# Shifted scores on four row tiles, score banks read once by ScalarE, output projection one step later, and new orders on all engines

## The edit

The shifted scores are issued for both score tensors together: the mask products alternate between them, and each of the six products of high and low parts goes to four row tiles in a row instead of two. ScalarE takes the exponential of a score tensor once, and makes the f16 part from the f32 part in SBUF; a new semaphore `exp_read` tells TensorE that the bank may be written. The output projection of a group is done two steps after its scores instead of one, in bank 1 or 2 by turns; keys go to bank 1 and queries and layernorm transposes to bank 2 (before: keys to bank 2, the others to bank 1). The second layernorm of a group follows three to four steps after its scores instead of two. The orders of the work within a step are:

The core of the diff:

```diff
                 if p == 0:
-                    wait(pe, k_copied, g)
+                    wait(pe, q_copied, g)
+                    wait(pe, h2_added, g - 4)
...
+                    wait(pe, h2_added, g - 3)
                 else:
                     pe.wait_ge(ln_low_ready, groups(g + 2))
-                project(g, w_k_high, w_k_low, 2, k_done, part)
...
-                for b in range(2):
-                    for s in range(4):
+                for s in range(4):
+                    for b in range(2):
                         at = (b * 4 + s) * ROWS
                         for j in range(2):
                             tile = slice(TILE * j, TILE * (j + 1))
                             pe.matmul(scores[b][:, j, s * ROWS:(s + 1) * ROWS],
                                       aux_keys_wide[tile, at:at + WIDE], aux_bf[tile, :],
                                       start=(s == 0), stop=False, skip_group_check=True)
-                    for half in range(HALVES):
-                        for k, (ks, qs) in enumerate(products):
+                for half in range(HALVES):
+                    for k, (ks, qs) in enumerate(products):
+                        for b in range(2):
                             for j in range(2):
                                 r = 32 * (2 * b + j)
                                 mm = pe.matmul(heads_of(b, j, half, n),
                                                ks[r:r + 32, half, p, 0:n], qs[r:r + 32, p, half, :, :],
                                                start=False, stop=(half == 1 and k == 2), skip_group_check=True)
-                    mm.then_inc(shifted_done, 1)
+                            if half == 1 and k == 2:
+                                mm.then_inc(shifted_done, 1)
...
-                wait(pe, q_copied, groups(g + 3))
+                if g % 2:
+                    wait(pe, q_copied, groups(g + 5))
+                else:
+                    wait(pe, k_copied, groups(g + 4))
+                wait(pe, h2_added, g)
                 products = [(attn_high, w_proj_high), (attn_high, w_proj_low), (attn_low, w_proj_high)]
                 for k, (xs, ws) in enumerate(products):
                     for c in range(HALVES):
-                        mm = pe.matmul(bank[1][0:n, 0:DIM], xs[:, c, 0:n], ws[:, c, :],
...
+            def plain_scores(g, p, b):
+
+                n = rows_of(g)
+                if b == 0:
+                    pe.wait_ge(q_plain_ready, g + 1)
+                    pe.wait_ge(k_parity_ready, g + 1)
+                elif isinstance(g, int) and g == 1:
+                    pe.wait_ge(k_copied, 2)
+                    keep_busy(bank[1], AWAIT_EXP)
+                wait(pe, exp_read, 2 * g - 1 + b)
+                for j in range(2):
+                    tile = slice(TILE * j, TILE * (j + 1))
+                    pe.matmul(scores[b][0:n, j, 0:4 * ROWS], plain_queries[tile, 0:n],
+                              plain_keys[tile, :, :], start=True, stop=False, skip_group_check=True)
+                for half in range(HALVES):
                     for j in range(2):
-                        tile = slice(TILE * j, TILE * (j + 1))
-                        pe.matmul(scores[b][0:n, j, 0:4 * ROWS], plain_queries[tile, 0:n],
-                                  plain_keys[tile, :, :], start=True, stop=False, skip_group_check=True)
-                    for half in range(HALVES):
-                        for j in range(2):
-                            r = 32 * (2 * b + j)
-                            mm = pe.matmul(heads_of(b, j, half, n),
-                                           q_plain[r:r + 32, half, p, 0:n], k_parity[r:r + 32, p, half, :, :],
-                                           start=False, stop=(half == 1), skip_group_check=True)
-                    mm.then_inc(scores_done, 1)
...
-            def exponentials(g):
-
+            def exponentials(g, b):
+
+                n = rows_of(g)
+                act.wait_ge(shifted_done, 2 * g + 1 + b)
+                wait(act, probs_low_ready, 2 * g - 1 + b)
+                act.activation(probs[0:n, b * 8:(b + 1) * 8, 0:n].rearrange("p (j s) t -> p j s t", j=2),
+                               scores[b][0:n, :, 0:4 * ROWS].rearrange("p j (s t) -> p j s t", s=4)[:, :, :, 0:n],
+                               ACT.Exp).then_inc(exp_read, 1)
+
+            def round_probs(g, b):
                 n = rows_of(g)
                 if isinstance(g, int) and g == 0:
                     act.wait_ge(probs_zeroed, 4)
-                for b in range(2):
-                    act.wait_ge(shifted_done, 2 * g + 1 + b)
-                    wait(act, probs_low_ready, 2 * g - 1 + b)
-                    wait(act, pv_done, 2 * g - 1 + b)
-                    for dst in (probs[0:n, b * 8:(b + 1) * 8, :], slots_of(probs_high, b, n)):
-                        ins = act.activation(dst[:, :, 0:n].rearrange("p (j s) t -> p j s t", j=2),
-                                             scores[b][0:n, :, 0:4 * ROWS].rearrange("p j (s t) -> p j s t", s=4)[:, :, :, 0:n], ACT.Exp)
-                    ins.then_inc(exp_done, 1)
-                    if g % 2 == 0 and g + 2 + b < GROUPS:
-                        layernorm(g + 2 + b, b)
+                act.wait_ge(exp_read, 2 * g + 1 + b)
+                wait(act, pv_done, 2 * g - 1 + b)
+                act.activation(slots_of(probs_high, b, n), probs[0:n, b * 8:(b + 1) * 8, 0:n], ACT.Copy).then_inc(exp_done, 1)
...
+            inverse_deviation(GROUPS - 1, SECOND, aggr2_done, eps2_added, rstd2_ready)
...
+            second_layernorm(GROUPS - 2)
+            second_statistics(GROUPS - 1)
+            second_layernorm(GROUPS - 1)
```

More of the change, by code:

```diff
@@ L343, in turn_layernorms @@
             def turn_layernorms(g):
-                wait(pe, h2_added, g - 2)
+                pe.wait_ge(h_added, groups(g + 2))
                 pe.wait_ge(ln_ready, g + 2)
@@ L534, in keep_busy @@
+                for half in range(HALVES):
+                    for j in range(2):
+                        r = 32 * (2 * b + j)
+                        mm = pe.matmul(heads_of(b, j, half, n),
+                                       q_plain[r:r + 32, half, p, 0:n], k_parity[r:r + 32, p, half, :, :],
+                                       start=False, stop=(half == 1), skip_group_check=True)
+                mm.then_inc(scores_done, 1)
             def keep_busy(out_bank, count):
@@ L549, in step @@
                     if tail and i < GROUPS:
-                        pe.wait_ge(k_copied, GROUPS)
+                        pe.wait_ge(q_copied, GROUPS)
+                        pe.wait_ge(h2_added, i - 2)
                         keep_busy(bank[2], AWAIT_PROBS)
[L552 to L556, removed]
                     if runs(i, 0):
                         turn_max(i)
+                    if runs(i, -1):
+                        weighted_values(i - 1, 1 - p, PV_FIRST)
                     if runs(i, 3):
                         patches(i + 3, 1)
-                else:
[L562 to L565, removed]
+                    if runs(i, -1):
+                        if tail:
+                            pe.wait_ge(h2_added, i - 2)
+                            keep_busy(bank[1 if p else 2], AWAIT_LOW_PROBS)
+                        weighted_values(i - 1, 1 - p, PV_SECOND)
+                    if runs(i, 0):
+                        shifted_scores(i, q)
+                    if runs(i, -2):
+                        output_projection(i - 2)
+                    if runs(i, 1):
+                        plain_scores(i + 1, 1 - p, 0)
+                    if tail and i <= GROUPS:
+                        pe.wait_ge(h2_added, i - 2)
+                        keep_busy(bank[1 if p else 2], AWAIT_DIVIDE)
+                    if runs(i, -1):
+                        turn_attention(i - 1)
+                    if runs(i, 1):
+                        values(i + 1, 1 - p)
+                    if runs(i, 1):
+                        plain_scores(i + 1, 1 - p, 1)
+                    if isinstance(i, int) and i == -2:
+                        pe.wait_ge(consts_loaded, 32)
+                        keep_busy(scores[1][:, 0, :], AWAIT_LAYERNORM)
+                    if runs(i, 2):
+                        turn_layernorms(i + 2)
+                else:
                     if isinstance(i, int) and i == -1:
@@ L578, in step @@
                     if runs(i, 1):
                         queries(i + 1)
[L580 to L598, removed]
+                    if runs(i, -1):
+                        if tail:
+                            pe.wait_ge(h2_added, i - 2)
+                            keep_busy(bank[1 if p else 2], AWAIT_LOW_PROBS)
+                        weighted_values(i - 1, 1 - p, PV_SECOND)
+                    if isinstance(i, int) and i == -1:
+                        turn_masks()
+                        pe.wait_ge(masks_ready, 2)
@@ L693, in copy_queries @@
                 wait(act, scores_done, 2 * g)
```

(155 more changed lines are left out.)

88 lines of the change are left out of this document (20 added, 68 removed).

## What the kernel has to compute

```python
h = einsum(patches, W_tok) + b + pos                  # (64, 36, 256)
h = concat([cls_tok, h], axis=1)                      # (64, 37, 256)
x = layernorm(h)
k, q, v = [(x @ W.T).heads(16) * 256**-0.5 for W in (W_key, W_query, W_value)]
scores = where(causal, q @ k.T * 16**-0.5, -inf)
h = h + (softmax(scores) @ v) @ W_proj.T * 256**-0.5
y = layernorm(h)
h = h + (fp8(y) @ fp8(W_ffn).T * scales + bias)       # fp8 scale from the largest |y| of all rows
```

## The kernel as it stood

| | |
|---|---|
| time of three runs, median | 316.35 us |
| profiled execution, its own time | 316.63 us |
| its span in the trace | 314.5 us |
| TensorE busy over the span (PE) | 278.4 us, 89% |
| VectorE (DVE) | 242.8 us, 77% |
| GpSimd (POOL) | 198.0 us, 63% |
| ScalarE (ACT) | 185.4 us, 59% |
| granted TensorE clock, 60 to 270 us / from 280 us | 1.00 / 0.50 of full speed |

### Its profile

One profiled execution on the slowest core, in us unless ns is written; L12 is line 12 of the kernel. 1 busy time (PEld: TensorE's weight loads), 2 busy tenths in 40 slices (PEclk: granted clock), 3 DMA queues, 4 the chain that ended last, 5 costly groups with the idle time before them and its releaser, 6 DMA issues.

```text
span 314.5 us, 8115 instructions
## 1 busy us (share of the span) xinstructions
PE 278.4 (89%) x3095; PEld 222.9 (71%) x3095; DVE 242.8 (77%) x590; ACT 185.4 (59%) x326; POOL 198.0 (63%) x264
## 2 busy tenths in 40 slices
PE   7689999999999999999999999999999999436773
PEld 4568688779778778787887897797787767324442
DVE  3348677879888889788888888797887866667882
ACT  4337764773684575576557647736834752079972
POOL 4444967977976976986887779779666765100000
PEclk9799999999999999999999999999999999955555
DMA  7702030030020020110200300300000000002332
GB/s 241 229 19 87 0 91 3 2 89 0 2 90 2 6 83 3 46 45 2 75 16 0 90 2 1 89 2 2 3 1 2 2 0 2 1 3 58 87 89 77
DMA packets 8068, 12.91 MB, mean 41 GB/s; under 512 B 1600, under 2 KB 4318, under 8 KB 8030
## 3 DMA queue, kind: packets, MB, share of 16 engines
q1 hardware_dynamic: 8030, 12.39, 13.8%
HBM read 9.97 MB, written 2.42 MB: 39 GB/s over the span
## 4 chain that ended last, share of the span: by engine, by line
PE 37%; ACT 24%; issue 21%; DVE 4%; ACTq 0%; POOL 0%; POOLq 0%; DVEq 0%
PE bank L376 13%; ACT probs_high L734 6%; ACT probs L734 5%; PE scores L522 4%; PE bank L505 3%; PE scores L491 3%; PE bank L413 3%; PE scores L527 3%; ACT ln L675 2%; ACT ln_high L688 2%; ACT x_high L669 2%; ACT q_full L700 2%; PE bank L537 2%; ACT ffn_t L796 2%; DVE y_fp L1251 1%
## 5 line engine op out<-in xcount | busy, mean ns | idle before, releaser
L916 POOL TENSOR_TENSOR probs_low<-probs,probs_high 111x888 f16<-111x888 f32 (+1 forms) x44 | 79.6, 1830 | 12.0 <-ACT probs_high L734 12.0
L1034 DVE TENSOR_REDUCE row_max<-scores 111x8 f32<-111x888 f32 (+1 forms) x44 | 46.0, 1046 | 4.8 <-PE scores L527 4.5
L734 ACT ACTIVATE probs<-scores 111x888 f32<-111x888 f32 (+1 forms) x44 | 39.7, 903 | 10.3 <-PE scores L491 10.3
L734 ACT ACTIVATE probs_high<-scores 111x888 f16<-111x888 f32 (+1 forms) x44 | 39.9, 906 | 0.0
L877 POOL TENSOR_TENSOR var_eps<-mean_var,eps_col 111x1 f32<-111x1 f32 (+1 forms) x44 | 8.9, 203 | 46.2 <-DVE mean_var L999 23.3
L376 PE MATMUL bank<-w_tok_high,x_high 128*111 128x256 f32 (+1 forms) x120 | 35.3, 294 | 0.5 <-DVE h L991 0.5
L376 PE MATMUL bank<-w_tok_high,x_low 128*111 128x256 f32 (+1 forms) x120 | 33.5, 280 | 0.0
L376 PE MATMUL bank<-w_tok_low,x_high 128*111 128x256 f32 (+1 forms) x120 | 33.5, 279 | 0.0
L894 POOL TENSOR_TENSOR x_low<-x_sb,x_high 128x666 fp32r<-128x666 f32 (+1 forms) x20 | 31.3, 1567 | 2.7 <-ACT x_high L669 2.7
L1067 DVE TENSOR_REDUCE weighted<-bank 111x68 f32<-111x204 f32 (+1 forms) x88 | 27.4, 361 | 5.7 <-PE bank L413 5.6
L721 ACT ACTIVATE attn_high<-bank 128x222 fp32r<-128x222 f32 (+1 forms) x22 | 7.7, 348 | 36.6 <-PE bank L460 36.6
(11 more groups left out here) (149 smaller groups left out, 812.0 us busy)
## 6 DMA issues: line engine op xcount, KB each, us to landing
x_sb<-x_groups SPq DMA_DIRECT2D x22, 333.0 KB, 3.0
out<-h SPq DMA_DIRECT2D x10, 192.0 KB
w_tok_sb<-w_tok SPq DMA_DIRECT2D x2, 384.0 KB, 4.1
out<-h SPq DMA_DIRECT2D x10, 30.0 KB
w_k_sb<-w_k SPq DMA_DIRECT2D x1, 256.0 KB, 7.7
w_q_sb<-w_q SPq DMA_DIRECT2D x1, 256.0 KB, 7.9
w_v_sb<-w_v SPq DMA_DIRECT2D x1, 256.0 KB, 7.9
w_ffn_sb<-w_ffn SPq DMA_DIRECT2D x1, 256.0 KB, 5.4
```

The lines of the kernel that those rows point to most:

```text
L734: ins = act.activation(dst[:, :, 0:n].rearrange("p (j s) t -> p j s t", j=2), scores[b][0:n, :, 0:4 * ROWS].rearrange("p j (s t) -> p j s ...
L916: pool.tensor_tensor(slots_of(probs_low, b, n), probs[0:n, part, 0:n], slots_of(probs_high, b, n), ALU.subtract).then_inc(probs_low_ready, 1)
L1034: dve.tensor_reduce(row_max[0:n, :, 4 * b:4 * (b + 1)], scores[b][0:n, :, 0:4 * ROWS].rearrange("p j (s t) -> p j s t", s=4)[:, :, :, 0:n] ...
```

## Timing with the edit

New time over old: 1.0386, so slower.

The kernel with the change takes 328.69 us (median of four runs, 328.46 to 329.29) beside 316.4 us before. The ratio is 1.0386, with a 95% interval of 1.0357 to 1.0415: slower by 12.3 us. The forecast was 308 us, in 300 to 317.

The account below looks back on a forecast made before the run. The prediction took TensorE to bound the stretch, busy 197.96 of 205 us between 60 and 265 us. It summed 316.4 - 13 (scores) - 5 (bank wait) + 8 (new waits) + 2 (tail) = 308 us, range 300 to 317.

Parts of the forecast that it names:

- The faster scores: TensorE's shifted scores: four row tiles make twelve pairs six quads, 0.8 us less a group, taken as 0.6, 13 us over 22 groups.
- the 0.60 that the sum had kept: TensorE's shifted scores: the first 0.60 us of a group's expected 1.40 us, with mask products at 0.30 us per bank.
- may mostly go: TensorE's wait before L522, 5.7 us in all: mostly gone, as ScalarE frees a bank after 0.9 us instead of 1.8.
- Waits that replace the old ones cost perhaps 8 us: New waits after the reordering, put at perhaps 8 us added to the kernel's time.
- GpSimd's later low parts: GpSimd's low parts, 1.88 us each, start up to 1.5 us later because both exponentials now precede the first rounding.
- VectorE's sum of busy time: VectorE busy 9.0 of about 10.1 us a group, said to leave little slack for its new order.
- About 2 us into the tail: Kernel end: projection and second layernorm a step later add about 2 us of serial small operations.
- The strongest way to the other side: Quads gain nothing as weight loads serialize; later low parts stall weighted values 0.3 us a group: 320 us; slower, chance 0.15.

## Review

### Why the prediction was wrong

The prediction gave the faster shifted scores 13 us, a vanished wait for the score banks 5 us, new waits 8 us against it, a longer end 2 us against it, nothing for TensorE's clock, and came to 308 us, faster than the 316.4 us before. The kernel took 328.7 us, slower by 12.3.

**The main cause** is idle time that the new orders of TensorE and VectorE opened, and the fall of TensorE's clock behind it. To the full change one or both of two edits were made. With VectorE's weights work put back in front of the row maxima the kernel took 318.6 us, with the idle time before the keys filled by useless matmuls 321.2 us, and with both 312.1 us: the two together gave back 16.6 us, more than the whole loss of 12.3 us.

**The faster scores** were right in kind and too small in size. The prediction worked out 0.8 us a group and took 0.6, in doubt whether four weight loads would hold the products up. They did not: the scores of a group went from 2.21 to 1.30 us, 0.9 us, or 20 us over 22 groups. The four products went at the rate of two, and the mask products took 0.49 us instead of the 0.60 that the sum had kept. Yet this gain was not had by itself: with the four tiles as the only change to the kernel before it took 335.8 us; TensorE then waited 27.2 us for the score banks instead of 6.7, and its clock was low for 3.4 us in every period. With each bank also read only once the wait fell to 8.2 us and the time only to 334.1.

**The wait for the score banks, which "may mostly go"**, went in part: 3.1 us of 6.7 are left over the whole span, 3.6 us gained instead of 5.

**"Waits that replace the old ones cost perhaps 8 us"** is the step that failed. With the other terms as measured (20 us for the scores, 3.6 for the banks, 5.2 for the longer end) the sum would be 298 us, so by difference waits and clock cost about 31 us instead of 8. That is an estimate, as the terms of a pipeline need not add up; 16.6 us of it are what the two edits gave back. The prediction priced waits by their own length and left out the clock. It also looked for them at GpSimd's later low parts, and at VectorE's sum of busy time instead of what VectorE's operations would run beside. Two waits did the damage.

The first: VectorE's work on the fp8 weights was moved from in front of both row maxima to between them, where GpSimd is making the low parts. Three of its operations, each of 128x512 elements, of 0.47, 0.43 and 0.42 us took 3.12, 1.69 and 3.16 us, and TensorE waited 3.62 and 1.65 us for the maximum behind them. The Trainium skill, "SBUF — State Buffer", section "Who interferes with whom", states that VectorE in its two-port modes, which `tensor_scalar` can enter, and GpSimd take a shared pair of ports for a whole instruction each, and that the one which issues later is fully blocked. The trace agrees: the slow operations end 0.3 us after GpSimd's, and moved to where GpSimd has only operations on one column under way they take 0.47, 0.43 and 0.42 us again. The weights work between 37 and 90 us and the clock's fall behind it made 52.2 us, at a granted clock of 0.87, out of two periods that take 42.4 us, at 1.00, with it put back.

The second: before, the weighted values stood between the layernorm transposes and the keys, and hid ScalarE's copy of the transposes. Now the keys follow directly, and TensorE is idle 0.88 us in every period (two steps), 0.3 us more just before. That is 1.2 us of 22. But in three of the seven periods from 90 to 245 us the clock then went to 1.2 GHz for about 3.4 us: it is 0.96 and 0.70 in the 5 us slices from 110 to 120 us. These three periods take 22.8 to 23.5 us, the other four 21.3 to 21.9, and a period before took 22.2. Filling the gap with useless matmuls shortens nothing, and still gave 7.5 us back, 4.8 of them in these seven periods, where the clock then stays at 2.4 GHz throughout. The Trainium skill, "TensorE: Matmul & The Clock Gate", section "A second HAM failure mode: psum-queue depth-cycling", describes a kernel whose TensorE idles briefly between groups of matmuls often enough that the clock moves back and forth. The full change agrees, with gaps of 0.30 and 0.88 us.

**"About 2 us into the tail"** was too small. From the start of the last layernorm transposes (245.1 us, before 238.2 us) to the end the kernel takes 5.2 us more. Of these, 2.4 us come before VectorE's last sum of weighted values; the clock falls once more there (0.77 and 0.89 in the 5 us slices from 245 to 255 us), and with the gap at the keys filled the end is 1.6 us shorter. The other 2.7 us come behind that sum. Four second layernorms instead of two come after the last weighted values, each behind GpSimd's power function and on one set of small buffers, about 2.3 us apart. VectorE's timeline after:

```profile
279.08 0.40 DVE L1122 TENSOR_SCALAR normed<-h,mean_var,rstd 111x256 f32<-111x256 f32 x1
...
281.41 0.41 DVE L1122 TENSOR_SCALAR normed<-h,mean_var,rstd 111x256 f32<-111x256 f32 x1 [0.18 <-POOL rstd L936]
...
286.09 0.40 DVE L1122 TENSOR_SCALAR normed<-h,mean_var,rstd 37x256 f32<-37x256 f32 x1 [0.92 <-POOL rstd L936]
```

The one left out is at 283.77 us. Before, only two came there, at 271.25 and 274.02 us. From the last group's first sum of the second bank to the largest |y| it is 9.2 us (277.77 to 286.98) instead of 6.5 (268.40 to 274.91). The 2.7 us were read from the traces, and no run took them away.

**The strongest way to the other side** named the weight loads and stalls at the weighted values, for 320 us. That is nearer to the measured time, but by luck: the loads held nothing up, and TensorE's waits at the weighted values add up to about 2 us, where 0.3 us a group would be 7.

What stays open: in the middle, a period with the clock held is 21.2 us, 0.9 us under the 22.2 of before, where the scores alone are 1.8 us shorter. The filled 0.9 us at the keys and the 0.3 us before the transposes account for it in size, but no run took them away. For the kernels with the old orders and four tiles, 335.8 and 334.1 us, no run separated the clock from the waits.

### What to carry to other kernels

Where TensorE bounds a stage, price a new wait twice, by its length and by the clock that may fall behind it: here 0.88 us a period, with 0.30 us just before, was enough for that. So list the gaps that a new order opens, and if one can't be closed, fill it with idle matmuls and look at the time. When VectorE's SBUF-to-SBUF `tensor_scalar` work changes its place, look at what GpSimd does at that time, and not only at VectorE's own queue. Before a piece on the bounding engine is made shorter, ask what it will then run into: here it was the score banks, and when they came free earlier as well, it was the layernorm, the parity keys and the rest of the values.

### What the runs showed of the hardware

- Matmuls on four row tiles of 32 rows, 222 columns of fp32r each, into four banks, go in 0.10 us for the four, the same as two before. The weight loads of 32x111 did not hold them up.
- A VectorE `tensor_scalar` of 128x512 f32 or int32 in SBUF took 0.42 to 0.47 us beside small GpSimd operations, and 1.69 to 3.16 us when it began while a large one ran.
- Useless matmuls made the kernel 7.5 us faster, with the clock kept at 2.4 GHz from 50 us to the end of pass one. The same gaps did not bring it down in every period: in the full change, with 0.30 and 0.88 us, it fell in every second one. With the tiles alone, with waits of 0.98, 0.32 and 1.24 us, it fell in each.
